# Transformer with routed experts on one core: engine orders read from strings, a sum as the GpSimd pause

### What does this kernel compute?

```
x = x + _L0_attn_ref(_layernorm(x), wq, wk, wv, wo)          # 4 k/v heads
x = x + _L0_ffn_ref(_layernorm(x), router_w, router_b, w1, w2)
#   e = argmax(softmax(x @ router_w + b));  y = silu(a) * g @ w2[e] * max_prob
x = x + _L1_attn_ref(_layernorm(x), W_q, W_dkv, W_uk, W_uv, W_o, ...)   # latent k/v, rotary
x = x + _L1_ffn_ref(_layernorm(x), gate_w, gate_b, w1, b1, w2, b2)
#   two best experts per row:  y = sum_e gate_e * (relu(x @ w1[e] + b1) @ w2[e] + b2)
return x
```

### What was edited?

The scheduler, its durations and its tables of times go. In their place stand one string of letters per engine, in which a letter is the next step of a kind, and a string with the PSUM bank of each use. The two groups of four per layer stay, the constants that describe them are only written in a more general form. GpSimd now pauses behind every second indirect DMA of an unbroken run of them, and the pause is an addition over the same 128x4 elements in place of a power.

```diff
-                if s.kind in INDIRECT:
-                    s.pause = in_a_row >= MOST_IN_A_ROW and late < 2 * PAUSE
-                    in_a_row = 1 if late >= PAUSE - 1e-6 else in_a_row + 1
-                else:
-                    in_a_row = 0
...
+                if engine == "pool":
+                    s.pause = s.kind in INDIRECT and in_a_row == MOST_IN_A_ROW
+                    in_a_row = (1 if s.pause else in_a_row + 1) if s.kind in INDIRECT else 0
...
+LETTERS = {
...
+    "scatter 0": "1", "scatter 1": "2", "send 0": "3", "send 1": "4", "add 0": "5", "add 1": "6", "store 0": "7", "store 1": "8",
...
+    "pool": (
+        "bbggggmbpppmpggbppmpppppppbgmpppgppbmppppppbpgmppgbppppmppppbppmpgppbppgpmppppppbmbpppggppppp11p11p11m1p11111111p1pppppmggbpppmppp"
...
+        "11pppp11p1p1bmp1p1p11p1p11mp1pppppppppbpp33333b33333333332222222222222222222222222222222233333333333443443443443443434434434434434"
+        "4344344344344344444444RR"),
...
-                pool.tensor_tensor(r_small[:, 2, 0:QT], consts[:, C_EPS:C_EPS + QT], consts[:, C_HALF:C_HALF + QT], ALU.pow).then_inc(paused, 1)
+                pool.tensor_tensor(r_small[:, 2, 0:QT], consts[:, C_EPS:C_EPS + QT], consts[:, C_HALF:C_HALF + QT], ALU.add).then_inc(paused, 1)
...
+    def read_orders(self):
+        number = dict.fromkeys(SORTED, 0)
+        for engine, letters in ORDERS.items():
...
+            queues = {letter: iter(steps) for letter, steps in queues.items()}
+            in_a_row = 0
+            for letter in letters:
+                s = next(queues[letter])
+                self.orders[engine].append(s)
...
+    def take_banks(self):
+        banks = iter(BANKS)
+        for s in self.orders["pe"]:
...
+            bank = int(next(banks))
```

More of the change, by code:

```diff
@@ L23 @@
 FCH = FFN // P
-HALVES = 2
-GB = BATCHES // HALVES
+GB = 4
 GT = GB * QT
 TOPK = (1, 2)
-SLOTS = tuple(GT * k + EXPERTS - 1 for k in TOPK)
-MAXSLOTS = max(SLOTS)
+GROUPS_OF = ((range(0, 4), range(4, 8)), (range(0, 4), range(4, 8)))
+ALL_GROUPS = tuple((layer, g) for layer in range(2) for g in range(len(GROUPS_OF[layer])))
+SLOTS = tuple(tuple(QT * len(batches) * k + EXPERTS - 1 for batches in groups) for k, groups in zip(TOPK, GROUPS_OF))
+MAXSLOTS = max(max(ns) for ns in SLOTS)
+MAXGROUPS = max(len(ns) for ns in SLOTS)
 EPS = 1e-5
@@ new lines, in fills_of, with group_of, is_last, rooms @@
+def fills_of(layer):
+    return [(g, first) for g, ns in enumerate(SLOTS[layer]) for first in range(0, ns, FILL_SLOTS)]
+def group_of(layer, b):
+    return [g for g, batches in enumerate(GROUPS_OF[layer]) if b in batches][0]
+def is_last(layer, b):
+    return b == GROUPS_OF[layer][group_of(layer, b)][-1]
+def rooms(layer, g):
+    return [b % GB for b in GROUPS_OF[layer][g]]
+def batch_at(layer, g, x):
+    return GROUPS_OF[layer][g][0] // GB * GB + x
+def first_tile(layer, g):
+    return QT * rooms(layer, g)[0]
@@ L282, with last_row @@
+def last_row(layer, x):
+    return QT * x + QT - 1, TOPK[layer] - 1
 @dataclass
@@ L302 @@
     y: object = None
-    at: float = 0.0
     n: int = 0
@@ new lines @@
+ENGINES = {
+    "load_rest": "sp", "load_x": "sp", "fill": "sp", "load_expert": "sp", "stats": "dve pool", "norm": "act", "turn": "pe act",
+    "q0": "pe act dve", "kv0": "pe act dve", "lat": "pe act", "lat_turn": "pe act", "v1": "pe act", "rotate": "pe dve", "rotate_k": "pe dve",
+    "sum": "pool", "hi": "act pool", "mid": "act pool", "park": "sp", "stacks": "sp", "max": "pe dve", "m_hi": "pe act dve", "m_mid": "act pool",
+    "m_park": "sp", "m_load": "sp", "score": "pe act", "values": "pe", "normalise": "pe dve", "turn_ctx": "pe act", "project": "pe dve",
+    "logits": "pe dve", "route": "dve act", "choose": "dve", "places": "pe dve", "scatter": "pool", "mark": "dve", "fetch_w1": "sp",
+    "fetch": "sp", "turn_rows": "pe act", "first": "pe act", "second": "pe", "send": "pool", "combine": "pool dve", "take_back": "sp",
+    "add": "dve", "store": "sp"}
@@ L521, with slot_before, variant @@
 MOST_IN_A_ROW = 2
-PAUSE = 1.0
-URGENCY = 0.03
-HAND_OVER = 0.2
-TURNED = 0.5
-LATE = float("inf")
-def apart(s):
-    return s.kind == "add" and s.b == HALVES - 1 and s.x == 1
+def slot_before(layer, g, x, n):
+    slots = [(layer, j, k) for j in range(len(SLOTS[layer])) for k in range(SLOTS[layer][j])]
+    k = slots.index((layer, g, x)) - n
+    return slots[k] if k >= 0 else None
+def apart(s):
+    return s.kind == "add" and batch_at(1, s.b, s.x) == APART
+def variant(s):
+    return s.kind + " " + str(s.x if s.kind in ("stats", "norm", "turn", "load_x") else s.b)
@@ new lines, in takes_part @@
+def takes_part(s, engine):
+    on = ENGINES[s.kind].split()
+    if s.kind == "norm" and s.x == "lat":
+        on += ["pool"]
+    if s.kind == "score" and s.y in MASKS:
+        on += ["pool"]
+    if s.kind == "values" and s.y and s.x % 2:
+        on += ["act"]
+    if s.kind == "first" and s.layer == 0:
+        on += ["dve"]
+    if s.kind == "fetch" and s.layer:
+        on += ["dve"]
+    if s.kind == "second":
+        on += ["dve"] if s.layer else ["act"]
+        if s.layer == 0 and (s.x % OUT_GROUP == OUT_GROUP - 1 or s.x == SLOTS[0][s.b] - 1):
+            on += ["sp"]
+    if s.kind == "add" and apart(s):
+        on = ["act", "pool"]
+    return engine in on
@@ new lines, in all_steps, with put @@
+def all_steps():
+    out = []
+    def put(kind, layer=0, b=0, x=None, y=None):
+        out.append(Step(kind, layer, b, x, y))
+    for b in range(2, BATCHES):
+        put("load_x", x=b)
+    for n in range(REST_LOADS):
+        put("load_rest", x=n)
+    for layer in range(2):
+        for n in range(len(fills_of(layer))):
+            put("fill", layer, x=n)
+        for e in range(EXPERTS):
+            put("load_expert", layer, e)
+        for b in range(BATCHES):
+            for x in ("xn", "lat", "half") if layer else ("xn", "half"):
+                for kind in ("stats", "norm", "turn") if x != "lat" else ("stats", "norm"):
+                    put(kind, layer, b, x)
+            for kind in ("lat", "lat_turn", "v1", "rotate_k") if layer else ("q0", "kv0"):
+                put(kind, layer, b)
+            for x in "qk":
+                for kind in ("sum", "hi", "mid", "park") if layer else ("mid", "park"):
+                    put(kind, layer, b, x)
+            for f in range(2):
+                if layer:
+                    put("rotate", layer, b, "q", f)
+                put("stacks", layer, b, f)
+                for t in range(QT):
+                    for p0 in range(0, HALF_PAIRS, heads_a_bank(t)):
+                        put("max", layer, b, f, (t, p0))
+                for kind in ("m_hi", "m_mid", "m_park", "m_load"):
+                    put(kind, layer, b, f)
+            for quad in range(4):
+                for u in range(len(UNITS)):
+                    put("score", layer, b, quad, u)
+                for part in range(2):
+                    put("values", layer, b, quad, part)
+                if quad % 2:
+                    put("normalise", layer, b, quad)
+            for kind in ("turn_ctx", "project", "logits"):
+                put(kind, layer, b)
+        for g in range(len(SLOTS[layer])):
+            for kind in ("route", "choose", "places"):
+                put(kind, layer, g)
+            for k in range(TOPK[layer]):
+                for x in rooms(layer, g):
+                    if k:
+                        put("mark", layer, g, x)
+                    for t in range(QT * x, QT * x + QT):
+                        put("scatter", layer, g, x, (t, k))
+            for j in range(SLOTS[layer][g]):
+                for kind in ("fetch_w1", "first", "second", "send") if layer else ("fetch_w1", "first", "second"):
+                    put(kind, layer, g, j)
+            for q in range((SLOTS[layer][g] + 3) // 4):
+                put("fetch", layer, g, q)
+                put("turn_rows", layer, g, q)
+            for x in rooms(layer, g):
+                if layer == 0:
+                    for t in range(QT * x, QT * x + QT):
+                        put("combine", layer, g, x, (t, 0))
+                    continue
+                put("take_back", layer, g, x)
+                for k in range(TOPK[layer]):
+                    put("add", layer, g, x, k)
+                put("store", layer, g, x)
+    return out
@@ L783, in of_maximum, with group_before @@
-    def of_maximum(self, s, kind):
-        return self.by_kind[kind][s.n - 1] if s.n else None
-    def route_before(self, s):
-        k = 2 * s.layer + s.b // GB - 1
-        return [(self.of("choose", k // 2, k % 2), "dve")] if k >= 0 and s.b % GB == 0 else []
+    def group_before(self, layer, b):
+        k = ALL_GROUPS.index((layer, group_of(layer, b)))
+        return next(((j, g) for j, g in reversed(ALL_GROUPS[:k]) if b % GB in rooms(j, g)), None)
     def last_combine(self, layer, g):
-        return self.of("combine", layer, g, GB - 1, (GT - 1, TOPK[layer] - 1))
```

(191 more changed lines are left out.)

686 lines of the change are left out of this document (92 added, 594 removed), and 80 rows, old and new, of tables (LETTERS, WHEN).

### What did one profiled run look like?

One profiled execution on the slowest core, in us unless ns is written; L12 is line 12 of the kernel. 1 busy time (PEld: TensorE's weight loads), 2 busy tenths in 40 slices (PEclk: granted clock), 3 DMA queues, 4 the chain that ended last, 5 costly groups with the idle time before them and its releaser, 6 DMA issues.

```text
span 1053.2 us, 24952 instructions
## 1 busy us (share of the span) xinstructions
PE 898.2 (85%) x8964; PEld 593.9 (56%) x8964; DVE 650.5 (62%) x1266; ACT 614.9 (58%) x1170; POOL 583.2 (55%) x803
## 2 busy tenths in 40 slices
PE   4799999889998998889998889978889976888771
PEld 2345554448994454339884444534446866777661
DVE  1889898875557888754578978998651420111106
ACT  3278888754456786554437669865678533544431
POOL 3144444671017875751127757567664688687852
PEclk9999999989999898679999989978889986999976
DMA  6536532344645454417844154254213555666645
GB/s 149 125 96 175 142 98 67 106 133 158 214 128 145 139 141 129 136 42 237 240 132 104 61 134 130 86 138 127 60 29 91 160 161 147 199 179 179 179 152 173
DMA packets 136722, 142.75 MB, mean 136 GB/s; under 512 B 35036, under 2 KB 112924, under 8 KB 136444
## 3 DMA queue, kind: packets, MB, share of 16 engines
q1 hardware_dynamic: 130012, 127.61, 43.8%
q0 software_dynamic: 6592, 13.55, 4.0%
HBM read 100.32 MB, written 45.95 MB: 139 GB/s over the span
## 4 chain that ended last, share of the span: by engine, by line
PE 58%; DVE 16%; issue 9%; ACT 6%; DMA 5%; POOL 4%; SPq 1%; another core or an unknown queue 1%; DVEq 0%; ACTq 0%; POOLq 0%
PE psum L1669 13%; PE psum L1601 10%; DVE neg_max L1861 10%; PE psum L1679 10%; PE psum L1583 6%; PE psum L1557 5%; ACT scratch L1791 2%; PE psum L1563 2%; PE psum L1627 1%; PE psum L1652 1%; PE psum L1611 1%; PE psum L1636 1%; DMA w<-sorted_out,rows_of 1%; DMA rows_in<-sorted_in 1%; ACT hidden_t L1827 1%
## 5 line engine op out<-in xcount | busy, mean ns | idle before, releaser
L1861 DVE TENSOR_REDUCE neg_max<-psum 128x2 f32<-128x768 f32 (+3 forms) x352 | 380.2, 1120 | 61.8 <-PE psum L1563 53.0
L1791 ACT ACTIVATE scratch<-psum 128x1024 f32<-128x1024 f32 x320 | 316.6, 1021 | 93.1 <-PE psum L1583 80.2
L1434 POOL TENSOR_SCALAR_AFFINE_SELECT scratch<-scratch 128x512 f32<-128x512 f32 x256 | 160.0, 643 | 179.8 <-ACT scratch L1791 179.0
L1669 PE MATMUL psum<-rows_t,w_now 128*128 128x128 f32 x1360 | 179.3, 288 | 9.9 <-ACT rows_t L1687 5.3
L1669 PEld LDWEIGHTS psum<-rows_t,w_now 128*128 128x128 f32 x1360 | 168.3, 202 | 18.7 <-ACT rows_t L1687 7.9
L1601 PE MATMUL psum<-scratch,values 128*32 128x512 f32 (+3 forms) x2048 | 177.5, 469 | 0.5 <-POOL scratch L1434 0.5
L1557 PE MATMUL psum<-k_stack,q_stack 52*128 52x128 bf16 (+3 forms) x1024 | 138.9, 327 | 25.8 <-DVE neg_max L1861 11.9
L1679 PE MATMUL psum<-w,hidden_t 128*128 x992 | 135.7, 285 | 21.2 <-ACT hidden_t L1827 8.3
L1583 PE MATMUL psum<-q_stack,k_stack 55*128 55x512 bf16 (+3 forms) x1024 | 128.2, 322 | 15.4 <-DVE neg_max L1861 6.2
L1679 PEld LDWEIGHTS psum<-w,hidden_t 128*128 128x128 f32 x992 | 122.1, 195 | 31.0 <-issue 29.8
L1827 ACT ACTIVATE hidden_t<-psum,w_now 128x128 f32<-128x128 f32 x312 | 86.9, 377 | 86.0 <-PE psum L1669 52.1
(11 more groups left out here) (124 smaller groups left out, 999.2 us busy)
## 6 DMA issues: line engine op xcount, KB each, us to landing
w_now<-in_w SPq DMA_DIRECT2D x78, 322.0 KB
w_now<-in_w SPq DMA_DIRECT2D x46, 512.0 KB
q_stack<-q_parts SPq DMA_DIRECT2D x64, 192.0 KB, 4.0
q_parts<-q_parts SPq DMA_DIRECT2D x16, 384.0 KB
k_stack<-k_parts SPq DMA_DIRECT2D x32, 192.0 KB
rows_in<-sorted_in SPq DMA_DIRECT2D x18, 258.0 KB
sorted_in<-in_empty_rows SPq DMA_DIRECT2D x8, 516.0 KB
q_parts<-q_parts SPq DMA_DIRECT2D x16, 256.0 KB
```

The source lines that it names most:

```text
L1434: pool.affine_select(out=diag, in_=diag, compare_op=ALU.is_ge, fill=0.0, base=0, pattern=[[0, 4], [1, P]], channel_multiplier=-1).then_inc ...
L1669: ins = pe.matmul(bank[v.bank][:, c * P:(c + 1) * P], w1_now[layer][w.slot][:, n * FFN + c * P:n * FFN + (c + 1) * P], rows)
L1791: act.activation(expd[s.slot], psum[:, u.bank:u.bank + 2, :], ACT.Exp, scale=SCALE).then_inc(read[u.bank], 1)
L1861: return dve.tensor_reduce(out=out, in_=in_, axis=AX, op=op, negate=negate)
```

### What were the times without the change?

| what | value |
|---|---|
| median of 3 runs (lowest, highest) | 1055.08 us (1048.05, 1064.8) |
| profiled execution, its own time | 1055.09 us |
| its span | 1053.2 us |
| TensorE busy, matmul | 898.2 us (85%) |
| VectorE, ScalarE, GpSimd busy | 650.5, 614.9, 583.2 us |
| mean granted TensorE clock | 0.926 |
| chain that ended last | PE 58%, DVE 16%, issue 9%, ACT 6%, DMA 5%, POOL 4% |

### Faster or slower?

The kernel now needs 1.9% more time.

The change made the kernel slower: 1074.21 us (median of 10 runs, 1067.68 to 1079.87) against 1055.14 us before (10 runs), a ratio of 1.0193 with a 95% interval of 1.0154 to 1.0231. The profiled execution took 1077.15 us with a span of 1075.2 us. It was forecast at 1034 us, between 1008 and 1056 us.

What follows compares the result with a forecast made beforehand. TensorE was taken to bound attention, the first 780 us, and GpSimd to be as full or fuller in the experts of layer 1. The sum was 1055 - 16 (idle time regained) - 5 (attention lists) = 1034 us, between 1008 and 1056.

Steps and rivals of the forecast that it cites:

- What GpSimd saves: Experts of layer 1: each pause falls by 0.83 us, a pair's pitch from 3.56 to about 2.73 us, 42 us off GpSimd.
- That TensorE regains 16 us of idle time from this: Experts of layer 1: of 21.5 us TensorE idle time in three windows, about 16 us regained through GpSimd's shorter pauses.
- 13 us sooner: Last 32 scatters, experts of layer 1: their 16 shorter pauses should bring the last group's fetches 13 us forward.
- That the pauses hardly occur in attention: First 780 us: TensorE is the limit and pauses hardly occur; all 56 stand in the experts of layer 1.
- The lists of attention, 5 us of gain: Attention: its lists change everywhere, but with TensorE nearly full they gain only 5 us, with wide uncertainty.
- The strongest way to the other side: Attention's 780 us: new lists fit real durations worse; 2% costs 16 us, 5% ends at about 1078 us; no separate chance.

### Why was the prediction wrong?

**The main cause.** The shorter pause on GpSimd made the kernel slower; the new lists made it faster. All four combinations were measured. With the old lists the power as pause takes 1051.6 us and the sum 1085.3 us, a ratio of 1.031 (1.0255 to 1.0365). With the new lists the power takes 1026.2 us, a ratio of 0.976 (0.9708 to 0.9811) to the kernel before, and the sum 1074.2 us, 1.0193 times the kernel before. So the lists, with their own choice of 63 places to pause in place of 56, are worth about 25 us with the long pause and some 12 us with the short one (1.031 against 1.0193), and the sum costs 34 us on the old lists and some 46 us on the new ones (1.0193/0.976 = 1.044, of 1026). Three sums in a row as pause took 1027.0 us on the new lists, the same as one power: what counts is how long the pause lasts, not which operation it is.

**What GpSimd saves: right.** A sum was forecast to take 0.21 us in place of 1.04, and two indirect DMAs with their pause 2.73 us in place of 3.56; they take 2.66, and GpSimd's busy time fell by 48.5 us, from 583.2 to 534.7, where 42 were forecast for the experts of layer 1.

**That TensorE regains 16 us of idle time from this: wrong, and the step that failed.** The forecast took the pause for lost time of GpSimd that delays the fetches of the last group, and gave a shorter one no cost. The runs showed that TensorE's signals come late without this gap. For each slot of rows TensorE makes a first product, ScalarE an activation on it, TensorE a second product on that, and VectorE adds a bias. With 0.39 us free between pairs of indirect DMAs, in place of 1.27, ScalarE and VectorE began on TensorE's results 6 to 13.5 us after the matmuls' recorded ends: two of TensorE's first products end at 858.7 and 859.6 us, and the activations on them begin at 867.45 and 873.15 us. From the last group's places to the end ScalarE waited 51.9 us for its activations' inputs on releases that match no recorded end of work; with the power back no such wait is listed. TensorE then stood still itself, since its next product needed the activation. The scatters of the last group did not end 13 us sooner either, but at 906.7 us, against 903.0 before: GpSimd waited 14.8 us for marks that VectorE could only make behind results which reached it late. With the power back these waits disappeared, and with the old lists and the sum 9.6 us of them appeared, so the lists did not cause them. From the last group's places to the end the kernel took 205 us before, 224 after, and 192 with the new lists and the power.

**What is late, the product or its signal?** Take the first product that ended at 859.6 us. TensorE's next work was a second product of 2.07 us, which began at 868.74 and ended at 870.81. The activation on the first began at 873.15, the bias on the second at 873.24, each 0.02 us after its semaphore was updated (873.13 and 873.22). Had the matmuls themselves been late, done one behind the other, the two updates would lie at least the second product's own time apart, more than 1 us; they lie 0.09 us apart. So the reading is that the matmuls were done and their signals were held back and let go together. The Trainium skill, in "Perfetto Trace Analysis", section "Tensor Engine Instruction (MATMUL, LD_WEIGHTS)", says that the end which the profiler gives for TensorE is estimated, and that the semaphore update follows only when PSUM has acknowledged the bytes and is then propagated. The trace agrees that the update is an event of its own: over the kernel after it comes 0.02 us (median) behind the nearest recorded end of a matmul that gives it, and 8.7 and 13.5 us behind it here. What holds it is not shown: the runs tie it to indirect DMAs that follow each other closely, not to a path in the chip.

**That the pauses hardly occur in attention: right in their number, wrong in their weight.** All 56 were put in the experts of layer 1; four stood at 208 to 432 us, and in the kernel after nine stand between 218 and 724 us. Those nine alone carry 1.3%, some 14 us: with one sum there and three sums in all other pauses the kernel took 1039.6 us (ratio 0.99 to before), with three sums everywhere 1027.0 (0.9769). Ahead of 835 us VectorE and ScalarE waited 55.5 us on releases without a recorded end in the kernel after, 15.3 us in the kernel before.

**The lists of attention, 5 us of gain: right in sign, too small.** With the pause unchanged the new lists took 2.4% off, 25 us. In the profiled executions, of the kernel before and of the new lists with the power, the places of the last group's rows were known 10 us sooner (838.6 against 848.3 us) and the stretch from there was 12 us shorter (192.7 against 205.0), so about half of the gain is not in the attention at all.

**The strongest way to the other side** was seen in lists that fit the real durations badly. The time did end slower, but the lists were not the reason, and the length of the pause stood among no risks of the forecast. The kernel before had two hints that were passed over. An instruction whose result nobody reads stood 56 times behind exactly two indirect DMAs, so it was there for its duration. And VectorE had six waits, up to 2.9 us, for signals of TensorE that no recorded end explains, all in the attention, with one core running.

### What carries over to other kernels?

An instruction that computes nothing may be there for its duration: before it is made cheaper, ask what other engines do in that gap, and measure the cheap form alone. If ScalarE and VectorE wait on "remote" or an unknown queue in a program for one core, put their starts beside the recorded ends of the matmuls, and look at what GpSimd issues in that time. In this kernel runs of indirect DMAs were cheap with one gap of 0.93 to 1.27 us behind every second (1026 to 1027 us), nearly so with 0.66 to 1.00 us (1034 us), and dear with a gap of 0.4 us behind each or behind every second (1065 and 1074 us). A change that joins a new schedule with a new cost should be read as two changes, since here the loss from the one hid a gain of 2.4% from the other.

### What did the runs show of the hardware that was not expected?

- TensorE's signals came up to 13.5 us after the recorded ends while GpSimd issued indirect DMAs of 0.96 to 1.00 us each with gaps of 0.30 and 0.39 us. With gaps of 0.30 and 0.93 us or more no such wait of ScalarE or VectorE was listed in the last stretch.
- While the last group's scatters ran, two gaps of 0.40 us per pair (0.80 us in all) left 25.7 us of waits of ScalarE on signals without a recorded end (16.9 and 8.8), gaps of 0.66 and 0.30 us (0.96 us in all) 2.2 us. A fifth more free time, most of it in one piece, took nearly all of them away.
- A short run is enough: in the attention of the kernel after, behind a run of scatters with three gaps of 0.39 us (218.6 to 224.3 us), VectorE waited 6.8 us for a signal of TensorE and ScalarE 6.7 us, and began at 227.97 and 226.53 us. With three sums as pause ScalarE still waited 4.6 us at that place, so the long pause does not end such waits everywhere.
- GpSimd's own instructions did not suffer: an indirect DMA takes 0.98 to 1.00 us in the mean with either pause. The sum takes 0.21 us for 128x4 elements where the power took 1.04.
